# Context conversions moved to the end of each tile's slot, and the projections of the next batch put elsewhere, in a fused GRU, cross-attention and product-key kernel

## The chip, the cores and the metric

One core of one Trainium2 chip runs the whole program. The metric is device time in microseconds (us) of one execution, lower is better; the kernel before takes 416.72 us (median of 3 runs).

## The reference, cut to what matters

The input x has 4 batches of 512 tokens with 256 features (f32), the context 4 batches of 1601 rows. Three residual layers follow one another; the change lies in the second.

```python
x = x + gru(_layernorm(x))            # bidirectional minGRU
x = x + xattn(_layernorm(x), ctx)     # the change lies here
x = x + ffn(_layernorm(x))            # product-key expert layer

# xattn
q = jnp.einsum('bsd,ed->bse', x, Wq)
k = jnp.einsum('btd,ed->bte', context, Wk)
v = jnp.einsum('btd,ed->bte', context, Wv)
dots = jnp.einsum('bse,bte->bst', q, k) * scale
attn = jax.nn.softmax(dots, axis=-1)
out = jnp.einsum('bst,bte->bse', attn, v)
```

## The kernel before

Products keep f32 accuracy by splitting each operand into a high fp32r part and a low one (operand minus high), with three matmuls for each product (`split_products`, lines 75 to 77). Every operand thus needs two steps: ScalarE (ACT) copies it into the high part, then VectorE (DVE) or GpSimd (POOL) subtracts to get the low part.

Attention (`stage_attention`) walks over 16 tiles of 128 tokens, four to a batch, in **slots** g = 0 to 18. At the start of slot g, TensorE (PE) computes the scores of tile g against the context (`scores`, four spans of 402 columns, 24 matmuls). Then come the slot's items, one list for all engines (`at_tile`), each engine doing its own part of each item in the list's order. A name such as P2.3 means kind P, tile 2, part 3:

- **E**: ACT takes the exponential of tile g's scores (lines 806, 809), after DVE has the row maximum (885 to 890).
- **P**: PE transposes probabilities into a bank of PSUM (line 1040), ACT copies the high part (766), DVE subtracts the low part (854). Parts 0 to 2 are four 128x128 blocks, part 3 is one block of 65 columns.
- **A, B**: PE multiplies a pair of tiles' probabilities by the context, upper and lower half of the features (1006 to 1008), parts 0 to 3 as those of P; A waits for the low part of P.
- **V, O, S**: the pair's sum is split (773, 868), multiplied by the value weights, added to x (859), and its moments taken (872).
- **X, Q**: for batch b, PE transposes the normalised tokens (`xn`, made by DVE's `normalise`, line 845; PE line 1030), and multiplies them by the query weights. X4 and X5 feed the queries of the next layer (F).

X, Q, P and O take turns in a **ring of three banks** (`pR`): an item can begin when the item three places ahead of it has been read. In even slots, O's and the first two P's are done between the score spans (marked by `EARLY`).

The context of the next batch comes in **15 pieces per batch**: SP loads piece n into one of four buffers (`raw`) once POOL is through with piece n-4, ACT copies its high part (`piece_high`, line 779), POOL subtracts its low part (line 756, semaphore `piece_lo`). `pieces_at(g)` gives slot g its pieces: four in each of the first three slots of a batch, the last three in the fourth. The first `scores` of a batch wait until all 15 are done (line 974: `pe.wait_ge(piece_lo, PIECES * b)`). ACT does the pieces of slots 0 and 1 behind the slot's items, and those of the later slots ahead of them. ACT, DVE, POOL and PE each work strictly in their program order, so what stands behind a waiting instruction waits too.

Of the kernel before, what the change touches and what calls it, by code (L numbers as in the profile page):

```python
# [11 lines left out]
P = 128  # L12
BATCH, SEQ, D = 4, 512, 256
TOKENS = BATCH * SEQ
TPB = SEQ // P
TILES = TOKENS // P
# [538 lines left out]
def stage_attention(nc, keep, d, ctx, sems):  # L555
# [22 lines left out]
    def at_tile(g):  # L578
        out = []
        for word in (ODD if g % 2 else EVEN).split():  # L580
            kind, _, back = word.partition("-")
            a = g - int(back or 0)
            if 0 <= a < TILES:
                out.append((kind[0], a, int(kind[1:] or 0)))
        if g == 0:
            out += [("X", 1, 0), ("X", 1, 1)]
        if g == 1:
            out = [("P", 0, 0), ("P", 0, 1), ("P", 0, 2), ("E", 1, 0), ("Q", 1, 0), ("P", 0, 3), ("Q", 1, 1)]
        b = (g + 2) // TPB
        if 2 <= b <= BATCH + 1 and (g + 2) % TPB == 0 and g < TILES or g == TILES:  # L590
            b = BATCH + 1 if g == TILES else b
            out.insert(out.index(("A", g - 2, 2)), ("X", b, 0))
            out.insert(out.index(("A", g - 2, 3)), ("X", b, 1))
        b = (g + 1) // TPB
        if 2 <= b < BATCH and (g + 1) % TPB == 0:
            out.insert(out.index(("P", g - 1, 0)), ("Q", b, 0))
            out.insert(out.index(("P", g - 1, 1)), ("Q", b, 1))
        if g == TILES:
            rest = [it for it in out if it[0] not in "EO"]
            out = rest[:2] + [("O", g - 4, 0), ("O", g - 3, 0)] + rest[2:]  # L600
        if g == TILES + 1:
            out = [it for it in out if it[0] in "BV"] + [("F", 0, 0), ("F", 0, 1)]
        if g == TILES + 2:
            out = [("O", g - 4, 0), ("O", g - 3, 0), ("S", g - 4, 0), ("S", g - 3, 0), ("F", 0, 2), ("F", 0, 3)]
        return out
# [2 lines left out]

    def between_scores(g, j):

        if g >= TILES or g % 2 and g > 1:
            return []
        if g == 1:
            return {2: [("P", 0, 0)], 3: [("P", 0, 1)]}.get(j, [])
        return [it for it in SLOTS[g] if it[0] in EARLY and EARLY[it[0]][0] == j and it[2] < EARLY[it[0]][1]]

    def early(g):
# [43 lines left out]
    def pieces_at(g):  # L661

        b, q = g // TPB, -(-PIECES // TPB)
        if b + 1 >= BATCH:
            n = PIECES * (BATCH - 1) + g - TPB * (BATCH - 1)
            return range(n, min(n + 1, len(pieces)))
        return range(b * PIECES + min(q * (g % TPB), PIECES), b * PIECES + min(q * (g % TPB + 1), PIECES))
# [91 lines left out]
    def scalar(act):  # L759

        def high(it):
            n = place[it]
            act.wait_ge(bank_full, n + 1)
            wait_overwrite(act, it)
            to, bank = half(it, 0, n)
            act.activation(to, bank, ACT.Copy).then_inc(bank_high, 1)  # L766

        def values_high(p):

            act.wait_ge(value_mm, 2 * NG * (p + 1))  # L770
            if p >= 1:
                act.wait_ge(bank_full, place[("O", 2 * p - 1, 0)] + 1)
            act.activation(vT[0][:].rearrange("p c n -> p (c n)"), pA[:], ACT.Copy).then_inc(value_high, 1)

        def piece_high(i):
            act.wait_ge(ld_piece[i % RAW], 16 * (i // RAW + 1))
            wait_context(act, i)
            _, raw, hi, _ = pieces[i]
            act.activation(hi, raw(i % RAW), ACT.Copy).then_inc(piece_hi, 1)  # L779

        def query(j):
            if j == 0:
                act.wait_ge(ld_bq, 16)
                act.wait_ge(piece_lo, len(pieces))
            if j < EVICTED:
                act.wait_ge(query_mm, j + 1)
                act.activation(keep["raw"][:, j], pS[:, j], ACT.Identity, bias=bq[:, j:j + 1]).then_inc(query_read, 1)

        act.wait_ge(gru["offset_ready"], LASTB + 1)
        for t in range(TPB):  # L790
            i = TPB + t
            last = act.activation(xn[:, t], x_all[:, i], ACT.Identity, scale=gru["rstd"][:, i:i + 1],
                                  bias=gru["offset"][:, i:i + 1])
        last.then_inc(xn_ready, 1)
        for g in range(TILES + 3):
            if 1 < g < TILES:
                for i in pieces_at(g):
                    piece_high(i)
            for it in SLOTS[g]:
                if it[0] == "E":  # L800
                    act.wait_ge(max_ready, g + 1)
                    if g >= 2:
                        act.wait_ge(bank_full, place[("P", g - 2, NG - 1)] + 1)
                        act.wait_ge(rinv_ready, g - 1)
                    full = (KB - 1) * WIDE
                    act.activation(prob[:, g % 2, 0:full].rearrange("p (b n) -> p b n", n=WIDE),  # L806
                                   pS[:, 0:KB - 1, 0:WIDE], ACT.Exp, bias=nmax[:, g % 2:g % 2 + 1],
                                   scale=ATT_SCALE, accum_out=part[:, g % 2, 0:1]).then_inc(exp_ready, 1)
                    act.activation(prob[:, g % 2, full:CTX], pS[:, KB - 1, 0:CTX - full], ACT.Exp,
                                   bias=nmax[:, g % 2:g % 2 + 1], scale=ATT_SCALE,  # L810
                                   accum_out=part[:, g % 2, 1:2]).then_inc(exp_ready, 1)
                elif it[0] == "F":
                    query(it[2])
                elif it[0] == "V":
                    values_high(it[1] // 2)
                elif it[0] in "XQP":
                    high(it)
            if g <= 1:
                for i in pieces_at(g):
                    piece_high(i)  # L820

    def vector(dve):
        chained = [0]
# [10 lines left out]
        def normalise(b):  # L834

            if b < BATCH:
                dve.wait_ge(root_ready, 1)
            else:
                dve.wait_ge(root3_ready, b - BATCH + 1)
            if b >= 2:  # L840
                dve.wait_ge(bank_full, place[("X", b - 1, DC - 1)] + 1)
            for t in range(TPB):
                i = (b % BATCH) * TPB + t
                mv, by = (mv2, rstd) if b < BATCH else (mv3, rstd3)
                last = dve.tensor_scalar(xn[:, t], x_all[:, i], mv[:, i, 0:1], by[:, i:i + 1],
                                         ALU.subtract, ALU.mult)
            last.then_inc(xn_ready, 1)
# [62 lines left out]
        for g in range(TILES + 3):  # L910
            if 0 <= g - 1 < TILES:
                h = (g - 1) % 2
                dve.wait_ge(exp_ready, 2 * g)
                link(dve.tensor_tensor(rowsum[:, h:h + 1], part[:, h, 0:1], part[:, h, 1:2], ALU.add))
                dve.reciprocal(rinv[:, (g - 1) % TPB:(g - 1) % TPB + 1], rowsum[:, h:h + 1])\
                    .then_inc(rinv_ready, 1)
            if g < TILES:
                row_max(g)
            if g == 0:
                left_moments(2)  # L920
                last_residual(0)
                last_residual(1)
            for it in SLOTS[g]:
                if it in early(g):
                    continue
                if it[0] == "O":
                    output(it[1])
                elif it[0] == "S":
                    new_moments(it[1])
                elif it[0] == "V":  # L930
                    values_low(it[1] // 2)
                elif it[0] in "XQP":
                    low(it)
            if g == 1:
                left_moments(3)
                dve.tensor_scalar(ve[:, 2 * TPB:], mv2[:, 2 * TPB:, 1], LN_EPS, None, ALU.add).then_inc(ve_ready, 1)
            if g >= 1 and g % TPB == 0 and g < TILES:
                normalise(g // TPB + 1)
            if g == TILES - 2:
                normalise(BATCH + 1)  # L940
            if TPB < g < TILES and g % TPB == 3:
                a = g - 3 - TPB
                dve.wait_ge(x3_ready, a + TPB)
                dve.tensor_scalar(ve3[:, a:a + TPB], mv3[:, a:a + TPB, 1], LN_EPS, None, ALU.add)\  # L944
                    .then_inc(ve3_ready, 1)

    def tensor(pe):
        def wait_gates(j):
# [1009 lines left out]
```

## Time and profile before

| | us |
|---|---|
| median of 3 runs (lowest to highest) | 416.72 (416.23 to 417.03) |
| the profiled execution's own time | 416.72 |
| its span, first to last instruction | 414.9 |
| PE busy | 391.7 (94%) |
| DVE, ACT, POOL busy | 300.5, 234.5, 215.9 |

The recurrence layer takes the first 85 us, attention lies from there to about 295 us (slot 0's scores, as the first, still beside the recurrence), and the last layer behind it. A row of the timeline gives start, duration, engine, line, operation, the tile written and the tiles read, the shape, how many instructions it merges, and in square brackets the idle time ahead of it and what ended it. The start of a following matmul lies ahead of the recorded end of the one before, since they are pipelined; the distance between starts is what one costs.

### The profile page before, as it was taken

The page shows a single profiled execution, that of the slowest core. Times are in us where ns is not written, and L with a number is a line of the kernel's source. Part 1 is how long each engine was busy: PE and PEld are TensorE (multiplying, and loading weights), DVE is VectorE, ACT ScalarE, POOL GpSimd, SP SyncE. Part 2 cuts the span into 40 slices and gives each one's busy share as a digit, 9 for nine tenths or more (in the row PEclk, how much of TensorE's full clock was granted, in tenths as well). Part 3 has the DMA queues.
Part 4 walks back from the last instruction along what each step waited for, and adds up shares of the span by engine and source line. Part 5 has one row for each costly group of instructions (what it writes and reads, how often), then busy time and mean ns, then how long its engine had stood idle before and what let it go on. Part 6 is the DMA issues. An engine that isn't in the chain of part 4 may idle for free. (4 is left out here: it accounts for less than half of the span.)

```text
span 414.9 us, 7700 instructions
## 1 busy us (share of the span) xinstructions
PE 391.7 (94%) x2537; PEld 362.7 (87%) x2537; DVE 300.5 (72%) x1096; ACT 234.5 (57%) x511; POOL 215.9 (52%) x208
## 2 busy tenths in 40 slices
PE   2999999999779999999999999999999979999877
PEld 1888888899679999999999999989878979999766
DVE  4889678786634858557675757662785988899996
ACT  3677759354655536444663433352466878677362
POOL 2588999764650524335231210000156777889994
PEclk9999999999989999999999999999999977999999
DMA  7800213004440232204221000000100000000101
GB/s 225 296 0 3 76 56 101 8 12 125 125 113 25 81 101 84 54 13 120 66 69 53 2 2 0 2 2 0 28 1 0 2 1 2 28 26 27 40 27 63
DMA packets 19991, 21.36 MB, mean 51 GB/s; under 512 B 3180, under 2 KB 16624, under 8 KB 19952
## 3 DMA queue, kind: packets, MB, share of 16 engines
q1 hardware_dynamic: 18832, 19.96, 16.4%
q10 hardware_dynamic: 1120, 0.92, 0.7%
q8 instruction: 20, 0.33, 0.3%
q14 instruction: 19, 0.16, 0.1%
HBM read 18.78 MB, written 2.10 MB: 50 GB/s over the span
## 5 line engine op out<-in xcount | busy, mean ns | idle before, releaser
L854 DVE TENSOR_TENSOR att_pTl<-context_pR,att_pTh 128x512 fp32r<-128x512 f32 x64 | 36.9, 587 | 32.5 <-ACT att_pTh L766 32.2
L1213 POOL TENSOR_TENSOR ffn_prod<-ffn_first,ffn_near 128x1024 f32<-128x1024 f32 (+1 forms) x29 | 54.1, 1882 | 2.1 <-DVE ffn_first L1613 2.1
L766 ACT ACTIVATE att_pTh<-context_pR 128x512 fp32r<-128x512 f32 x64 | 32.0, 514 | 38.5 <-PE context_pR L1040 38.5
L806 ACT ACTIVATE att_prob<-keep_pQ,att_nmax 128x1206 f32<-128x1206 f32 x16 | 20.3, 1268 | 43.8 <-DVE att_nmax L890 43.7
L885 DVE TENSOR_REDUCE att_mx<-keep_pQ 128x1 f32<-128x402 f32 x64 | 34.7, 566 | 12.0 <-PE keep_pQ L77 11.7
L1765 PE MATMUL ffn_pT<-keep_ident,ffn_prod 128*128 128x128 f32 x240 | 31.9, 291 | 6.2 <-POOL ffn_prod L1213 3.7
L1765 PEld LDWEIGHTS ffn_pT<-keep_ident,ffn_prod 128*128 128x128 f32 x240 | 30.0, 153 | 8.6 <-DVE ffn_hT L1644 4.8
L1006 PE MATMUL context_pA<-att_pTh,context_cNh 128*128 128x256 f32 (+1 forms) x104 | 31.7, 305 | 4.8 <-DVE att_pTl L854 4.8
L223 POOL TENSOR_TENSOR gru_z<-gru_z,gru_g 128x512 f32<-128x512 f32 x16 | 28.7, 1795 | 7.8 <-DVE gru_g L428 6.9
L741 POOL TENSOR_TENSOR keep_rstd<-att_ve,keep_mhalf 128x4 f32<-128x4 f32 x3 | 3.0, 1006 | 56.6 <-DVE att_ve L944 56.6
L1040 PE MATMUL context_pR<-keep_ident,att_prob 128*128 128x128 f32 (+1 forms) x208 | 32.0, 273 | 0.5 <-DVE att_pTl L854 0.5
L1006 PE MATMUL context_pA<-att_pTh,att_cNh 128*128 128x256 f32 (+1 forms) x104 | 30.9, 297 | 0.0
L1575 DVE MAX8 ffn_top<-ffn_e 128x8 f32<-128x32 f32 x256 | 29.2, 177 | 0.7 <-issue 0.3
L1007 PE MATMUL context_pA<-att_pTl,context_cNh 128*128 128x256 f32 (+1 forms) x104 | 29.6, 285 | 0.0
L1008 PE MATMUL context_pA<-att_pTh,context_cNl 128*128 128x256 f32 (+1 forms) x104 | 29.6, 285 | 0.0
L1008 PE MATMUL context_pA<-att_pTh,att_cNl 128*128 128x256 f32 (+1 forms) x104 | 29.0, 279 | 0.0
L1007 PE MATMUL context_pA<-att_pTl,att_cNh 128*128 128x256 f32 (+1 forms) x104 | 29.0, 279 | 0.0
L1040 PEld LDWEIGHTS context_pR<-keep_ident,att_prob 128*128 128x128 f32 (+1 forms) x208 | 24.9, 141 | 2.0 <-DVE att_pTl L854 0.7
L75 PE MATMUL keep_pQ<-gru_xTh,gru_wh 128*128 128x512 f32 x62 | 26.6, 429 | 0.0
L756 POOL TENSOR_TENSOR att_cNl<-keep_raw,att_cNh 128x512 fp32r<-128x512 f32 (+1 forms) x14 | 16.4, 1207 | 19.0 <-ACT att_cNh L779 19.0
L398 DVE TENSOR_TENSOR_SCAN gru_hT<-gru_c,gru_z 128x512 f32<-128x512 f32 x16 | 23.5, 1470 | 2.5 <-POOL gru_z L223 2.5
L1006 PEld LDWEIGHTS context_pA<-att_pTh,context_cNh 128*128 128x128 f32 (+1 forms) x104 | 20.3, 195 | 5.1 <-DVE att_pTl L854 5.1
(323 smaller groups left out, 1283.8 us busy)
## 6 DMA issues: line engine op xcount, KB each, us to landing
keep_raw<-in_ctxT SPq DMA_DIRECT2D x24, 256.0 KB, 2.7
keep_raw<-in_ctx SPq DMA_DIRECT2D x24, 256.0 KB, 2.8
out<-keep_x SPq DMA_DIRECT2D x16, 128.0 KB, 1.7
keep_x<-in_x SPq DMA_DIRECT2D x3, 512.0 KB, 10.5
gru_wout<-in_W_out SPq DMA_DIRECT2D x1, 512.0 KB, 8.5
keep_raw<-in_fWq SPq DMA_DIRECT2D x2, 256.0 KB
keep_raw<-in_ctxT SPq DMA_DIRECT2D x8, 32.5 KB, 3.9
keep_raw<-in_ctx SPq DMA_DIRECT2D x4, 65.0 KB
```

The source lines that it names most:

```text
L75: pe.matmul(out, lh, rh, start=(i == 0), stop=False)
L223: pool.tensor_tensor(z[:, n % ZB], z[:, n % ZB], g[:, u % 2], ALU.mult).then_inc(zg_ready, 1)
L766: act.activation(to, bank, ACT.Copy).then_inc(bank_high, 1)
L854: dve.tensor_tensor(to, bank, half(it, 0, n)[0].bitcast(F32), ALU.subtract).then_inc(bank_free, 1)
L885: last = dve.tensor_reduce(mx[:, h, j:j + 1], pS[:, j, 0:min(SPANS[j][1], CTX) - SPANS[j][0]], AX.X, ALU.max)
L1006: pe.matmul(out, l[0], r[0], start=(kt == 0), stop=False)
L1007: pe.matmul(out, l[0], r[1], start=False, stop=False)
L1008: last = pe.matmul(out, l[1], r[0], start=False, stop=(kt == CT - 1))
L1040: last = pe.transpose(bank[0:rows, m * P:(m + 1) * P], prob[:, a % 2, kt * P:kt * P + rows], ident[:])
L1213: return eng.tensor_tensor(prod[:, i % PB, a:b].rearrange("p h (i j) -> p h i j", j=KEYS), (factor if factor is not None else first[:, n % ...
L1575: ins = dve.max(top[:, n % 2, t, h, a:a + 2 * TOPK], e[:, n % 2, t, h, half * KEYS:(half + 1) * KEYS])
L1765: last = pe.matmul(pW[:, i % 2, c * P:(c + 1) * P], prod[:, i % PB, h, c * P:(c + 1) * P], ident[:], start=(h == 0), stop=(c == 0 and h == ...
```

## The change

The items stay the same; where they stand is changed:

- ACT now does the pieces of every slot behind all of the slot's items.
- Slot 1 does its first two P's behind all the scores of the slot, and E1 comes ahead of them; before, P0.0 and P0.1 stood between the score spans and E1 behind them.
- X and Q of batches 2 and 3 go from slots 6 and 7 (10 and 11) to the ends of slots 5 and 6 (9 and 10).
- X4 goes from slot 14 to the head of slot 16, X5 from slot 16 into slot 17, and DVE's normalising for them from slots 12 and 14 to the ends of slots 15 and 16.

```diff
@@ -582,24 +582,22 @@
             a = g - int(back or 0)
             if 0 <= a < TILES:
                 out.append((kind[0], a, int(kind[1:] or 0)))
+        b = g // TPB + 1
         if g == 0:
             out += [("X", 1, 0), ("X", 1, 1)]
         if g == 1:
-            out = [("P", 0, 0), ("P", 0, 1), ("P", 0, 2), ("E", 1, 0), ("Q", 1, 0), ("P", 0, 3), ("Q", 1, 1)]
-        b = (g + 2) // TPB
-        if 2 <= b <= BATCH + 1 and (g + 2) % TPB == 0 and g < TILES or g == TILES:
-            b = BATCH + 1 if g == TILES else b
-            out.insert(out.index(("A", g - 2, 2)), ("X", b, 0))
-            out.insert(out.index(("A", g - 2, 3)), ("X", b, 1))
-        b = (g + 1) // TPB
-        if 2 <= b < BATCH and (g + 1) % TPB == 0:
-            out.insert(out.index(("P", g - 1, 0)), ("Q", b, 0))
-            out.insert(out.index(("P", g - 1, 1)), ("Q", b, 1))
+            out = [("E", 1, 0), ("P", 0, 0), ("P", 0, 1), ("Q", 1, 0), ("P", 0, 2), ("Q", 1, 1), ("P", 0, 3)]
+        if 2 <= b < BATCH and g % TPB == 1:
+            out += [("X", b, 0), ("X", b, 1)]
+        if 2 <= b < BATCH and g % TPB == 2:
+            out += [("Q", b, 0), ("Q", b, 1)]
         if g == TILES:
-            rest = [it for it in out if it[0] not in "EO"]
-            out = rest[:2] + [("O", g - 4, 0), ("O", g - 3, 0)] + rest[2:]
+            out = [("X", BATCH, 0), ("O", g - 4, 0), ("P", g - 1, 0), ("X", BATCH, 1), ("O", g - 3, 0), ("P", g - 1, 1),
+                   ("S", g - 4, 0), ("S", g - 3, 0), ("P", g - 1, 2), ("A", g - 2, 0), ("P", g - 1, 3), ("A", g - 2, 1),
+                   ("A", g - 2, 2), ("A", g - 2, 3)]
         if g == TILES + 1:
-            out = [it for it in out if it[0] in "BV"] + [("F", 0, 0), ("F", 0, 1)]
+            out = [("B", g - 3, 0), ("B", g - 3, 1), ("X", BATCH + 1, 0), ("B", g - 3, 2), ("X", BATCH + 1, 1),
+                   ("B", g - 3, 3), ("V", g - 3, 0), ("F", 0, 0), ("F", 0, 1)]
         if g == TILES + 2:
             out = [("O", g - 4, 0), ("O", g - 3, 0), ("S", g - 4, 0), ("S", g - 3, 0), ("F", 0, 2), ("F", 0, 3)]
         return out
@@ -608,10 +606,8 @@
 
     def between_scores(g, j):
 
-        if g >= TILES or g % 2 and g > 1:
+        if g >= TILES or g % 2:
             return []
-        if g == 1:
-            return {2: [("P", 0, 0)], 3: [("P", 0, 1)]}.get(j, [])
         return [it for it in SLOTS[g] if it[0] in EARLY and EARLY[it[0]][0] == j and it[2] < EARLY[it[0]][1]]
 
     def early(g):
@@ -793,9 +789,7 @@
                                   bias=gru["offset"][:, i:i + 1])
         last.then_inc(xn_ready, 1)
         for g in range(TILES + 3):
-            if 1 < g < TILES:
-                for i in pieces_at(g):
-                    piece_high(i)
+            left = list(pieces_at(g)) if g < TILES else []
             for it in SLOTS[g]:
                 if it[0] == "E":
                     act.wait_ge(max_ready, g + 1)
@@ -815,9 +809,8 @@
                     values_high(it[1] // 2)
                 elif it[0] in "XQP":
                     high(it)
-            if g <= 1:
-                for i in pieces_at(g):
-                    piece_high(i)
+            for i in left:
+                piece_high(i)
 
     def vector(dve):
         chained = [0]
@@ -934,15 +927,15 @@
             if g == 1:
                 left_moments(3)
                 dve.tensor_scalar(ve[:, 2 * TPB:], mv2[:, 2 * TPB:, 1], LN_EPS, None, ALU.add).then_inc(ve_ready, 1)
-            if g >= 1 and g % TPB == 0 and g < TILES:
+            if g >= 1 and g % TPB == 0 and g // TPB + 1 < BATCH:
                 normalise(g // TPB + 1)
-            if g == TILES - 2:
-                normalise(BATCH + 1)
             if TPB < g < TILES and g % TPB == 3:
                 a = g - 3 - TPB
                 dve.wait_ge(x3_ready, a + TPB)
                 dve.tensor_scalar(ve3[:, a:a + TPB], mv3[:, a:a + TPB, 1], LN_EPS, None, ALU.add)\
                     .then_inc(ve3_ready, 1)
+            if TILES - 1 <= g <= TILES:
+                normalise(BATCH + g - TILES + 1)
 
     def tensor(pe):
         def wait_gates(j):
```

What stands in a row on ACT around slots 1 and 2, before. Here `keep_xT0h` is X1, `att_qT1h` Q1, `att_pTh` P (65x128 is a part 3), `att_prob` E, and `att_cTh1`, `att_cNh1` are pieces (batch 1's context).

```order
L806 ACTIVATE att_prob,att_part<-keep_pQ,att_nmax 128x1206
L809 ACTIVATE att_prob,att_part<-keep_pQ,att_nmax 128x395
L766 ACTIVATE att_qT1h<-context_pR 128x512
L766 ACTIVATE att_pTh<-context_pR 65x128
L766 ACTIVATE att_qT1h<-context_pR 128x512
L779 ACTIVATE att_cTh1<-keep_raw 128x512 x3
L779 ACTIVATE att_cTh1<-keep_raw 128x65
L779 ACTIVATE att_cNh1<-keep_raw 128x512 x4
L766 ACTIVATE att_pTh<-context_pR 128x4x128 x3
L806 ACTIVATE att_prob,att_part<-keep_pQ,att_nmax 128x1206
L809 ACTIVATE att_prob,att_part<-keep_pQ,att_nmax 128x395
L766 ACTIVATE att_pTh<-context_pR 65x128
```

And after:

```order
L762 ACTIVATE att_pTh<-context_pR 128x4x128 x2
L762 ACTIVATE att_qT1h<-context_pR 128x512
L762 ACTIVATE att_pTh<-context_pR 128x4x128
L762 ACTIVATE att_qT1h<-context_pR 128x512
L762 ACTIVATE att_pTh<-context_pR 65x128
L775 ACTIVATE att_cTh1<-keep_raw 128x512 x3
L775 ACTIVATE att_cTh1<-keep_raw 128x65
L762 ACTIVATE att_pTh<-context_pR 128x4x128 x3
L800 ACTIVATE att_prob,att_part<-keep_pQ,att_nmax 128x1206
L803 ACTIVATE att_prob,att_part<-keep_pQ,att_nmax 128x395
L762 ACTIVATE att_pTh<-context_pR 65x128
L775 ACTIVATE att_cNh1<-keep_raw 128x512 x4
```

The four pieces `att_cNh1` of slot 2 stood ahead of P1.0 to P1.2 and now stand behind E2 and P1.3; the two rows of E1, which stood behind three P's, now stand directly ahead of these rows.

ACT around the end of slot 3, the last of batch 0, before (`att_vTh` is V0, `context_cTh0` the first pieces of batch 2's context):

```order
L779 ACTIVATE att_cNh1<-keep_raw 128x512 x2
L779 ACTIVATE att_cNh1<-keep_raw 65x256
L806 ACTIVATE att_prob,att_part<-keep_pQ,att_nmax 128x1206
L809 ACTIVATE att_prob,att_part<-keep_pQ,att_nmax 128x395
L766 ACTIVATE att_pTh<-context_pR 128x4x128 x3
L773 ACTIVATE att_vTh<-context_pA 128x512
L766 ACTIVATE att_pTh<-context_pR 65x128
L779 ACTIVATE context_cTh0<-keep_raw 128x512 x3
```

And after:

```order
L800 ACTIVATE att_prob,att_part<-keep_pQ,att_nmax 128x1206
L803 ACTIVATE att_prob,att_part<-keep_pQ,att_nmax 128x395
L762 ACTIVATE att_pTh<-context_pR 128x4x128 x3
L769 ACTIVATE att_vTh<-context_pA 128x512
L762 ACTIVATE att_pTh<-context_pR 65x128
L775 ACTIVATE att_cNh1<-keep_raw 128x512 x2
L775 ACTIVATE att_cNh1<-keep_raw 65x256
L762 ACTIVATE att_pTh<-context_pR 128x4x128 x3
```

The last three pieces of batch 1's context (`att_cNh1` x2 and 65x256) stood ahead of E3, a whole slot before slot 4's scores need them; now they stand behind P2.3, the last item of slot 3. The same holds for slots 7 and 11.

DVE around the step from slot 15 to slot 16, before (`att_vTl` is V12, the 65x128 row P14.3, the `keep_x` row O12 and O13; X4 and the normalising for X5 stood one slot earlier):

```order
L854 TENSOR_TENSOR att_pTl<-context_pR,att_pTh 128x4x128 x3
L868 TENSOR_TENSOR att_vTl<-context_pA,att_vTh 128x512
L854 TENSOR_TENSOR att_pTl<-context_pR,att_pTh 65x128
L944 TENSOR_SCALAR att_ve3<-keep_mv3 128x4
L914 TENSOR_TENSOR att_rowsum<-att_part 128x1
L915 RECIPROCAL att_rinv<-att_rowsum 128x1
L854 TENSOR_TENSOR att_pTl<-context_pR,att_pTh 128x4x128 x2
L859 SCALAR_TENSOR_TENSOR keep_x<-context_pR,att_rinv,keep_x 128x256 x2
```

And after (`att_xn` is the normalising for X4, `keep_xT0l` X4):

```order
L847 TENSOR_TENSOR att_pTl<-context_pR,att_pTh 128x4x128 x3
L861 TENSOR_TENSOR att_vTl<-context_pA,att_vTh 128x512
L847 TENSOR_TENSOR att_pTl<-context_pR,att_pTh 65x128
L935 TENSOR_SCALAR att_ve3<-keep_mv3 128x4
L838 TENSOR_SCALAR att_xn<-keep_x,keep_mv3,keep_rstd3 128x256 x4
L907 TENSOR_TENSOR att_rowsum<-att_part 128x1
L908 RECIPROCAL att_rinv<-att_rowsum 128x1
L847 TENSOR_TENSOR keep_xT0l<-context_pR,keep_xT0h 128x512
L852 SCALAR_TENSOR_TENSOR keep_x<-context_pR,att_rinv,keep_x 128x256
L847 TENSOR_TENSOR att_pTl<-context_pR,att_pTh 128x4x128
L847 TENSOR_TENSOR keep_xT0l<-context_pR,keep_xT0h 128x512
L852 SCALAR_TENSOR_TENSOR keep_x<-context_pR,att_rinv,keep_x 128x256
```

The normalising for X4 now stands directly ahead of X4 itself, which is the first item that PE meets in slot 16.

## Rows read from the trace of the kernel before

**Rows 1.** The page: busy us and share, instructions; granted clock by slice

```profile
PE 391.7 (94%) x2537; PEld 362.7 (87%) x2537; DVE 300.5 (72%) x1096; ACT 234.5 (57%) x511; POOL 215.9 (52%) x208
PEclk9999999999989999999999999999999977999999
```

**Rows 2.** Timeline of PE, slot 2: A0.0's first matmul (columns as told above)

```profile
116.27 0.58 PE L1006 MATMUL context_pA<-att_pTh,context_cNh 128*128 128x256 f32 x1 [4.83 <-DVE att_pTl L854]
```

**Rows 3.** Timeline of ACT, slots 1 and 2

```profile
106.34 1.82 ACT L779 ACTIVATE att_cTh<-keep_raw 128x512 fp32r<-128x512 f32 x4
...
110.84 0.63 ACT L779 ACTIVATE att_cNh<-keep_raw 128x512 fp32r<-128x512 f32 x1 [2.67 <-DMA keep_raw<-in_ctx]
...
114.91 1.55 ACT L766 ACTIVATE att_pTh<-context_pR 128x512 fp32r<-128x512 f32 x3
```

**Rows 4.** Windows: stretch, length, busy of PE, PEld, DVE, ACT, POOL; clock, DMA, GB/s

```profile
116.27:119.06 2.79, 2.79 (x13) 2.79 (x14) 1.93 (x5) 1.55 (x4) 0.74 (x1) 0.50 0.65 172
257.91:260.90 2.99, 2.99 (x28) 2.99 (x27) 2.65 (x9) 2.46 (x6) 0.00 (x0) 1.00 0.00 0
...
341.40:344.80 3.40, 3.20 (x15) 3.20 (x16) 3.26 (x32) 3.37 (x9) 0.93 (x2) 0.50 0.02 5
```

**Rows 5.** Timeline of DVE, slots 1 and 2

```profile
107.27 1.39 DVE L897 BATCH_NORM_STATS2 att_stats<-keep_x 128x6 f32<-128x256 f32 x4
...
110.38 1.52 DVE L885 TENSOR_REDUCE att_mx<-keep_pQ 128x1 f32<-128x402 f32 x3
115.52 1.29 DVE L854 TENSOR_TENSOR att_pTl<-context_pR,att_pTh 128x512 fp32r<-128x512 f32 x2 [3.62 <-ACT att_pTh L766]
```

**Rows 6.** Timeline of PE: P0.2, then Q1.0, and slot 2's first scores

```profile
102.08 0.60 PE L1040 MATMUL context_pR<-keep_ident,att_prob 128*128 128x128 f32 x4
102.44 0.48 PE L75 MATMUL context_pR<-keep_xT0h,keep_Mh 128*128 128x512 f32 x1
...
105.59 0.35 PE L75 MATMUL keep_pQ<-context_cTh,keep_qT0h 128*128 128x402 f32 x1
```

**Rows 7.** Timeline of PE, slot 3: last matmul of the scores

```profile
126.71 0.34 PE L77 MATMUL keep_pQ<-context_cTh,keep_qT0l 128*128 128x396 f32 x1
```

**Rows 8.** Timeline of ACT: E3, P2.0, later P2.3 and next pieces

```profile
128.08 1.27 ACT L806 ACTIVATE att_prob<-keep_pQ,att_nmax 128x1206 f32<-128x1206 f32 x1 [6.95 <-DVE att_nmax L890]
...
129.90 0.59 ACT L766 ACTIVATE att_pTh<-context_pR 128x512 fp32r<-128x512 f32 x1
...
133.60 0.27 ACT L766 ACTIVATE att_pTh<-context_pR 65x128 fp32r<-65x128 f32 x1
133.76 1.82 ACT L779 ACTIVATE context_cTh<-keep_raw 128x512 fp32r<-128x512 f32 x4
```

**Rows 9.** Timeline of DVE, slot 3: the low part of P2.0

```profile
130.53 0.69 DVE L854 TENSOR_TENSOR att_pTl<-context_pR,att_pTh 128x512 fp32r<-128x512 f32 x1 [2.48 <-ACT att_pTh L766]
```

**Rows 10.** Timeline of PE: P2.3, and the first scores of slot 4

```profile
132.78 0.27 PE L1040 MATMUL context_pR<-keep_ident,att_prob 128*65 128x128 f32 x1
132.81 0.43 PE L75 MATMUL keep_pQ<-att_cTh,att_qT1h 128*128 128x402 f32 x1
```

**Rows 11.** Timeline of POOL: last three pieces (batch 1), first four (batch 2)

```profile
120.38 3.23 POOL L756 TENSOR_TENSOR att_cNl<-keep_raw,att_cNh 128x512 fp32r<-128x512 f32 x3 [3.37 <-ACT att_cNh L779]
134.47 4.08 POOL L756 TENSOR_TENSOR context_cTl<-keep_raw,context_cTh 128x512 fp32r<-128x512 f32 x4 [10.86 <-ACT context_cTh L779]
```

**Rows 12.** Timeline of DVE, slots 14 to 16

```profile
264.61 1.37 DVE L845 TENSOR_SCALAR att_xn<-keep_x,keep_mv,keep_rstd 128x256 f32<-128x256 f32 x4
...
274.24 0.69 DVE L854 TENSOR_TENSOR att_pTl<-context_pR,att_pTh 128x512 fp32r<-128x512 f32 x1 [1.16 <-ACT att_pTh L766]
...
275.65 0.16 DVE L944 TENSOR_SCALAR att_ve<-keep_mv 128x4 f32<-128x4 f32 x1
```

**Rows 13.** Timeline of PE, slots 15 and 16: P14.3 with P15.0, and P15.2

```profile
273.78 0.71 PE L1040 MATMUL context_pR<-keep_ident,att_prob 128*65 128x128 f32 x5
...
277.54 0.60 PE L1040 MATMUL context_pR<-keep_ident,att_prob 128*128 128x128 f32 x4
```

## The prediction, made blind

> **What bounds the kernel now.** I read the page first. PE is busy for 94% of the span and has the full clock in all but three of the 40 slices [rows 1]. In attention, from 120 to 260 us, the windows leave PE no idle time at all; there, only a new wait of PE or fewer PE instructions can move the end, and the instructions are the same. So I looked for PE's idle stretches. The timeline shows one large one in attention: A0.0 starts at 116.27 after 4.83 us, released by DVE's low part of P1.0 [rows 2]. That was late because ACT was: it did pieces from 106.34 on, waited for a DMA ahead of the piece at 110.84, and came to P1.0's high part only at 114.91 [rows 3]. Behind the idle stretch PE ran at half clock (1.2 GHz): 13 matmuls in 2.79 us, where a stretch of the same kind at full clock (2.4 GHz) has 28 in 2.99 [rows 4]. At 2.99 / 28 = 0.107 us each, 13 of them take 1.4 us, so this cost **1.4 us** more. The change goes for these 6.2 us. What it does elsewhere is the question.
>
> **Slots 1 and 2.** Four pieces no longer stand ahead of P1.0 on ACT, so ACT's wait for the DMA holds nobody. What is late next? In slot 1, P0.2 needs the bank of P0.0 back. Before, P0.0 was read during the scores; now it comes behind E1. The scores of slot 1 end without the two P's between them at 102.08 - 2 x 0.36, about 101.3 [rows 6]. In slot 3, where E also comes first, the last score matmul starts at 126.71 and ends its turn 0.2 later, E starts at 128.08, the next P on ACT at 129.90 and its low part at 130.53 [rows 7, 8, 9]: 1.2 + 1.8 + 0.6 us. PE follows a low part's start by 116.27 - 115.52 = 0.75 us [rows 2, 5]. So P0.2 can start at 101.3 + 4.4 = 105.7. PE has done P0.0, P0.1 and Q1.0 (the time from 102.44 to 105.59 holds both Q's and P0.3, 1.5 for one Q) by 103.5, and waits 2.2 us. With P0.2, Q1.1 and P0.3 behind it, slot 2 begins at about 107.8 instead of 105.59 [rows 6]. DVE comes 2.1 us later as well: its moments start at 109.4 instead of 107.27, and the three maxima behind them, 3.1 us on, at 112.5; they end at 114.0 [rows 5], then comes P1.0. A0.0 starts at 114.75 instead of 116.27, which is -1.5, and the half clock behind a remaining wait of only some 1.3 us should not come: -1.4. **Sum -2.9 us.** Bounds: -6.2 if nothing new is late, 0 if DVE is later still.
>
> **The last three pieces of a batch.** This is the term that decides. At the end of slots 3, 7 and 11 PE goes from P2.3 straight to the next batch's scores, 132.78 and 132.81 [rows 10], which need all 15 pieces. Before, the last three were through at 120.38 + 3.23 = 123.61 [rows 11], 9 us ahead. Now ACT takes them only behind P2.3, and ACT can't do P2.3 ahead of PE's transpose at 132.78, the last thing PE does before it needs the pieces. ACT starts P2.3 at 133.60 (V0 stands ahead) and the next piece at 133.76 [rows 8], 0.98 us behind PE's P2.3; at the ends of slots 7 and 11 that distance is the same. POOL starts 0.71 later, at 134.47, and three such subtractions take 3.23 us [rows 11] (3.22 and 3.23 at the other two). So PE gets its release 0.98 + 0.71 + 3.23 = 4.92 us behind P2.3's start, where it now goes on after 0.03: **4.9 us of idle PE, three times, 14.7 us.** Nothing covers it: no item stands between. The order of POOL and of SP's loads is unchanged, and the buffers are filled long before (SP waits for POOL alone, four pieces back), so no DMA is added. Bounds for one: 3.2 if ACT's part were hidden, 5.6 if POOL is slowed as in its four-piece row (4.08 for four) by DVE.
>
> **The clock behind each wait.** The idle time of 4.83 us was followed by a half-clock stretch that cost 1.4. A wait of 4.9 us is as long, so I take **1.4 each, 4.2 us**. Bounds: 0, if the stretch falls into the idle time, and 3.1, from the last layer, where the clock is at half level for two such stretches in a row (the second is 341.40 to 344.80 [rows 4]).
>
> **X and Q of batches 2 and 3.** They cost PE the same matmuls. At the ends of slots 5 and 9, X's second half needs the bank of P4.2, whose low part in the like place starts 274.24 - 273.78 = 0.46 us behind PE's part 3 [rows 12, 13]. So PE resumes at 0.46 + 0.75 = 1.2, where X.0 is done after 0.4: 0.8 of waiting, less two changes between transposes and matmuls saved. **0.6 each, 1.3 us** (0 to 2). Q at the ends of slots 6 and 10 finds its banks free.
>
> **Slot 16.** PE meets X4 first and needs its normalised tokens. DVE reaches them behind the small row at 275.65 and takes 1.37 us [rows 12], so X4 starts 275.7 + 1.4 + 0.05 - 273.78 = 3.35 us behind P14.3, instead of P15.0 at once. From there, to P15.2, lie X4 (2 x 0.36), O12 and O13 (0.78 each) and P15.0 and P15.1 (0.36 each), 3.0 us, and some 0.55 of waiting for banks: P15.2 starts at 6.9, before at 277.54 - 273.78 = 3.76 [rows 13]. Of the 3.1 us, 0.8 is X4's own work, which leaves slot 14: **+2.3 us**. Bounds 1, if DVE is ahead, and 3.7, with a half clock behind it. X5 in slot 17 stands between B's, its tokens ready one slot earlier; nothing.
>
> **The sum**, against the profiled execution's own time of 416.72 us (span 414.9 and 1.8 around it; it equals the median): 416.7 - 2.9 + 14.7 + 4.2 + 1.3 + 2.3 = **436.3 us**.
>
> A rule that speaks against this weight: the Trainium skill, Perfetto Trace Analysis, section Identifying the Most-Contended Engine, finds the engine to care for by occupancy, and ACT (57%) and POOL (52%) are far from it here. By that rule moving their work is free, and the sum would have only the PE-side terms; it is the third rival below.
>
> **The rivals.** (1) The clock stays full behind the new waits: 436.3 - 4.2 = **432.1**. For it: 1.2 GHz was granted only once in attention. Against: that was behind the only wait of this length. (2) The clock costs the larger bound at the three boundaries: 436.3 + 3 x 1.7 = **441.4**. For it: the longer low stretch in the last layer. Against: the work there is mostly small matmuls and transposes, here it is long ones. (3) The conversions are hidden, say because ACT's part 3 and V run ahead: 416.7 - 2.9 + 1.3 + 2.3 = **417.4**. It would need ACT to start the last pieces 4.9 us before PE's P2.3 ends; the program order on ACT forbids it. (4) The other side: the wait at A0.0 goes with its half clock, and the waits at boundaries, in slot 1 and at X4 do not come: 416.7 - 4.8 - 1.4 = **410.5**. The one mechanism is ACT freed from waiting for a DMA, and it decides if POOL is through with a batch's last piece before PE's part 3. POOL's busy share (52%) leaves room, but not at that place. (5) The waits come but are shorter than 3.5 us each, as bounded above: some **428**.
>
> **How the numbers follow.** Forecast 436.3 with chance 0.62; (1) 0.14; (2) 0.14; (5) 0.06; (3) 0.02; (4) 0.02. The range goes from 431, below (1) by 1.1 for the smaller bounds of X and slot 16, to 442, above (2), and leaves out (3), (4) and (5). Faster or slower by over 0.2% (0.8 us, about what a measurement can tell): slower 0.96, same 0.02, faster 0.02.
>
> **What would show it.** Right: PE waits of about 4.9 us, released by POOL's line for pieces, ahead of the first scores of slots 4, 8 and 12; half clock behind them; the wait at A0.0 down from 4.83 to 1 to 2 us, and a new wait of about 2 us ahead of P0.2; X4 waiting some 3.3 us for DVE. Wrong: no idle PE ahead of slots 4, 8 and 12, or other releasers. The last layer should be the same length to within 1.5 us. The forecast falls if ACT or POOL can be seen at the last three pieces before PE's part 3 has begun.

## The result, and the profile after

| | before | changed |
|---|---|---|
| median of 6 runs, us | 416.48 (415.53 to 417.05) | 439.1 (435.96 to 439.74) |
| the profiled execution's own time | 416.72 | 441.99 |
| its span | 414.9 | 440.2 |

The changed kernel is slower: ratio **1.053** (95% interval 1.0494 to 1.0565), 22.6 us between the medians. The forecast was 436.3 (431 to 442). The profiled execution is the slowest of the changed kernel's runs, 2.9 us above its median; the rows below are from it.

The page of the changed kernel, its first line and the clock by slice; the same two lines of before stand in [rows 1]:

```profile
PE 401.5 (91%) x2537; PEld 372.1 (85%) x2537; DVE 304.0 (69%) x1096; ACT 234.8 (53%) x511; POOL 216.8 (49%) x208
...
PEclk9999999999998999969999699997999998899999
```

PE has the same 2537 matmuls and weight loads. It was idle for 414.9 - 391.7 = 23.2 us before and is for 440.2 - 401.5 = 38.7 now, 15.5 more; its busy time grew by 9.8, since matmuls at half clock last longer. The clock line had one dent in attention before and has four now: the 8, the 6, the 6 and the 7 in the middle, three of them at the starts of slots 4, 8 and 12.

Who PE waited for, in total, how often, and the longest (the changed kernel's waits in attention):

```profile
PE keep_pQ L75 <- issue: 14.1, 3, 4.7
...
PE context_pR L1023 <- DVE att_xn L838: 3.2, 1, 3.2
...
PE context_pR L1033 <- DVE att_pTl L847: 2.0, 1, 2.0
PE context_pR L1023 <- DVE att_pTl L847: 1.0, 2, 0.5
```

14.1 us in three waits ahead of scores: those are the boundaries of the batches. The view names "issue", so it finds no releaser for them; which wait it is has to be read from the neighbours. Here is the end of slot 3 in the changed kernel, on PE (P2.3, then the first scores of slot 4), ACT (P2.3, then the last three pieces) and POOL, three answers of the timeline:

```profile
130.72 0.27 PE L1033 MATMUL context_pR<-keep_ident,att_prob 128*65 128x128 f32 x1
135.70 0.67 PE L75 MATMUL keep_pQ<-att_cTh,att_qT1h 128*128 128x402 f32 x1 [4.70 <-issue]
```

```profile
131.54 0.27 ACT L762 ACTIVATE att_pTh<-context_pR 65x128 fp32r<-65x128 f32 x1
131.70 1.45 ACT L775 ACTIVATE att_cNh<-keep_raw 128x512 fp32r<-128x512 f32 x3
```

```profile
132.40 3.19 POOL L752 TENSOR_TENSOR att_cNl<-keep_raw,att_cNh 128x512 fp32r<-128x512 f32 x3 [7.84 <-ACT att_cNh L775]
```

ACT starts the pieces 0.98 us behind PE's P2.3, POOL 0.70 later, POOL ends at 135.59, PE starts at 135.70. Before, PE went on 0.03 us behind P2.3 [rows 10]; now it is 4.98, so a boundary costs 4.95.

The starts of the first scores of the slots, and of the last layer's first transposes, taken from PE's timeline, divide the difference of the profiled executions (us):

| stretch | before | changed | difference |
|---|---|---|---|
| to slot 1 | 96.72 | 97.49 | +0.8 |
| slots 1 and 2 | 25.80 | 22.97 | -2.8 |
| slot 3 | 10.29 | 15.24 | +4.95 |
| slots 4 to 7 | 47.89 | 54.89 | +7.0 |
| slots 8 to 11 | 47.92 | 56.38 | +8.5 |
| slots 12 to 14 | 34.91 | 36.01 | +1.1 |
| slots 15 to 18 | 34.63 | 40.44 | +5.8 |
| last layer | 116.74 | 116.78 | 0.0 |

The sum is 25.3, the whole difference of the spans (414.9 and 440.2). The first row is no effect of the edit that can be seen: over all eleven profiles of this case slot 1 starts between 96.0 and 97.8 us, whatever the kernel.

The windows of the changed kernel behind its waits (length; busy us and count of PE, PEld, DVE, ACT, POOL; granted clock; DMA share, GB/s):

```profile
108.30:111.70 3.40, 3.40 (x12) 3.08 (x12) 2.03 (x7) 2.47 (x6) 1.24 (x2) 0.55 0.00 0
135.70:139.10 3.40, 3.40 (x11) 3.37 (x12) 0.58 (x1) 0.00 (x0) 0.00 (x0) 0.57 0.35 103
190.60:197.40 6.80, 6.80 (x27) 6.76 (x28) 1.82 (x4) 0.00 (x0) 0.85 (x1) 0.55 0.18 47
246.97:253.77 6.80, 6.80 (x31) 6.71 (x32) 2.12 (x4) 0.00 (x0) 0.87 (x1) 0.68 0.18 48
296.70:302.90 6.20, 6.20 (x31) 6.20 (x32) 3.06 (x6) 1.91 (x4) 0.70 (x1) 0.53 0.00 0
```

A granted clock near 0.5 is the 1.2 GHz level. It came behind all three boundaries, behind the wait for X4 (slot 16) and, at 108.3, some 2 us behind the new wait ahead of P0.2. The same slots with and without it give its price: slot 4 takes 13.20 us against 11.85 before (+1.35), slot 8 14.59 against 11.83 (+2.8), slot 12 13.80 against 11.88 (+1.9). The stretch of slot 12 cost less than that of slot 8 because about 2.5 us of it lay in the wait itself, against 0.8 (the granted clock is 0.58 from 244.0 to 246.97 us and 0.85 from 188.0 to 190.6). Most of the spread goes with the clock too: 435.96 us at a mean of 0.976, 437.57 at 0.969, 441.99 (the profiled one) at 0.961. Not all of it does, as another run at 0.961 took 439.57 us.

Slots 1 and 2 in the changed kernel, PE, with the one wait that is left there (P0.2), and DVE:

```profile
101.97 1.03 PE L1033 MATMUL context_pR<-keep_ident,att_prob 128*128 128x128 f32 x8
106.35 0.66 PE L1033 MATMUL context_pR<-keep_ident,att_prob 128*128 128x128 f32 x4 [1.95 <-DVE att_pTl L847]
...
115.70 0.36 PE L999 MATMUL context_pA<-att_pTh,context_cNh 128*128 128x256 f32 x1
```

```profile
112.54 0.15 DVE L907 TENSOR_TENSOR att_rowsum<-att_part 128x1 f32<-128x1 f32 x1
...
114.66 1.29 DVE L847 TENSOR_TENSOR att_pTl<-context_pR,att_pTh 128x512 fp32r<-128x512 f32 x2 [0.33 <-ACT att_pTh L762]
```

A0.0 at 115.70 has no idle time ahead of it, where it had 4.83 [rows 2]: its operand was ready at 114.66 + 0.75 = 115.4. At the other end, DVE's normalising and X4, which waits for it:

```profile
295.10 0.15 DVE L935 TENSOR_SCALAR att_ve<-keep_mv 128x4 f32<-128x4 f32 x1
295.16 1.37 DVE L838 TENSOR_SCALAR att_xn<-keep_x,keep_mv,keep_rstd 128x256 f32<-128x256 f32 x4
```

```profile
293.22 0.27 PE L1033 MATMUL context_pR<-keep_ident,att_prob 128*65 128x128 f32 x1
296.68 1.08 PE L1023 MATMUL context_pR<-keep_ident,att_xn 128*128 128x128 f32 x4 [3.19 <-DVE att_xn L838]
```

### The profile page after: what moved, and what is told of

Read it like the earlier page. It is cut to its first block and busy times, and to the rows that moved or that the text cites. A ratio compares the mean times of both kernels' runs of the same rounds, so it can differ in the third digit from the quotient of the medians.

```text
span 440.2 us, 7700 instructions
## 1 busy us (share of the span) xinstructions
PE 401.5 (91%) x2537; PEld 372.1 (85%) x2537; DVE 304.0 (69%) x1096; ACT 234.8 (53%) x511; POOL 216.8 (49%) x208
## 5 line engine op out<-in xcount | busy, mean ns | idle before, releaser
L847 DVE TENSOR_TENSOR att_pTl<-context_pR,att_pTh 128x512 fp32r<-128x512 f32 x64 | 36.8, 587 | 38.5 <-ACT att_pTh L762 38.3
L1758 PEld LDWEIGHTS ffn_pT<-keep_ident,ffn_prod 128*128 128x128 f32 x240 | 29.0, 149 | 9.0 <-DVE ffn_hT L1637 4.8
L223 POOL TENSOR_TENSOR gru_z<-gru_z,gru_g 128x512 f32<-128x512 f32 x16 | 29.6, 1850 | 8.8 <-DVE gru_g L428 8.8
L75 PE MATMUL keep_pQ<-att_cTh,att_qT1h 128*128 128x402 f32 (+1 forms) x64 | 24.2, 378 | 9.4 <-issue 9.4
L752 POOL TENSOR_TENSOR att_cTl<-keep_raw,att_cTh 128x512 fp32r<-128x512 f32 (+1 forms) x16 | 15.4, 995 | 32.0 <-ACT att_cTh L775 32.0
L999 PE MATMUL context_pA<-att_pTh,context_cNh 128*128 128x256 f32 (+1 forms) x104 | 30.8, 296 | 0.0
L75 PE MATMUL keep_pQ<-context_cTh,keep_qT0h 128*128 128x402 f32 (+1 forms) x64 | 24.2, 378 | 4.7 <-issue 4.7
```

Source lines behind the costliest of these rows:

```text
L75: pe.matmul(out, lh, rh, start=(i == 0), stop=False)
L223: pool.tensor_tensor(z[:, n % ZB], z[:, n % ZB], g[:, u % 2], ALU.mult).then_inc(zg_ready, 1)
L752: pool.tensor_tensor(lo, raw(i % RAW), hi.bitcast(F32), ALU.subtract).then_inc(piece_lo, 1)
L847: dve.tensor_tensor(to, bank, half(it, 0, n)[0].bitcast(F32), ALU.subtract).then_inc(bank_free, 1)
L999: pe.matmul(out, l[0], r[0], start=(kt == 0), stop=False)
L1758: last = pe.matmul(pW[:, i % 2, c * P:(c + 1) * P], prod[:, i % PB, h, c * P:(c + 1) * P], ident[:], start=(h == 0), stop=(c == 0 and h == ...
```

## The experiments

Theory W: the last three pieces of a batch, now behind the last item of their slot, hold PE at each boundary, and half clock follows. The rivals were that the moved items (X, Q, E, P) cost the time (F), that the half clock has another cause (C), and that it costs nothing (N). Ratios are to the kernel before on the same chip, with 95% intervals. The runs are from several chips, on which the kernel before took 416.5 to 417.7 us, so a difference of medians between two kernels ("less than the changed kernel" below) can be off by 1 us for that alone.

**The pieces alone.** Everything else as in the kernel before.

```diff
-            if 1 < g < TILES:
-                for i in pieces_at(g):
-                    piece_high(i)
             for it in SLOTS[g]:
...
-            if g <= 1:
+            if g < TILES:
                 for i in pieces_at(g):
                     piece_high(i)
```

> The kernel before with one part of the change alone: ACT does the pieces of slots 2 and up behind the slot's items. Theory W (the last three pieces of a batch hold PE): waits of 4.7 us ahead of the first scores of slots 4, 8 and 12 (14.1 us), the wait of 4.83 us at A0.0 gone with its half clock (-6.2), and half clock behind the new waits as in the changed kernel's profile (1.4 + 2.8 + 1.9 = 6.0). 416.5 - 6.2 + 14.1 + 6.0 = 430.4 us. Rival F (the conversions are free to move and the loss is due to the moved X, Q, E and P): 416.5 - 6.2 = 410.3 us, no idle PE at slots 4, 8 and 12.

Measured: 430.91 us, ratio 1.0315 (1.0284 to 1.0346). F, which asked for 410.3, falls. PE's waits in this kernel:

```profile
PE keep_pQ L75 <- issue: 14.1, 3, 4.7
...
PE context_pA L1003 <- DVE att_pTl L851: 1.1, 1, 1.1
```

The three waits are the same 14.1 us, and A0.0 still waits 1.1 us for DVE, where I had expected none.

**All but the pieces.** The changed kernel with the pieces of slots 2 and up ahead of the items.

```diff
             left = list(pieces_at(g)) if g < TILES else []
+            if g > 1:
+                for i in left:
+                    piece_high(i)
+                left = []
```

> The changed kernel with all pieces placed as before (slots 2 and up ahead of the items): what the moved E, P, X and Q do alone. Theory: slot 1 costs 2.0 us of waiting for P0.0's bank, the wait at A0.0 stays 3 to 5 us with its half clock (1.4), X at the ends of slots 5 and 9 costs 0.7 each, slot 16 costs 2.3 plus a half clock of 2.7: 416.5 + 2.0 + 1.4 + 5.0 - 1.0 = 424 us. Rival (the moved items are free, or gain): 417 us or less.

Measured: 425.85 us, ratio 1.0201 (1.0152 to 1.0251). The moved items are no gain by themselves; they cost 2.0%. With the pieces alone (+3.15%) the two halves add up to 5.2%, the whole is 5.3%. PE waits here 3.9 us at A0.0, 3.2 at X4 and 1.9 at P0.2.

**The last three pieces ahead again.** This undoes the one thing that W blames.

```diff
             left = list(pieces_at(g)) if g < TILES else []
+            if g % TPB == TPB - 1:
+                for i in left:
+                    piece_high(i)
+                left = []
```

> The changed kernel with the pieces of slots 3, 7 and 11 (the last three of a batch) ahead of the slot's items again, all else as changed. Theory W: the waits at slots 4, 8 and 12 go (14.1 us) and the half clock behind them (6.0): 439.1 - 20.1 = 419.0 us. Rival C (the half-clock stretches in the later batches have another cause, such as the moved X and Q): only 14.1 us go, 425.0 us, and low granted clock is still seen near slots 8 and 12.

Measured: 419.74 us, ratio 1.0048 (1.003 to 1.0066). That is 19.4 us less than the changed kernel, 20.1 expected; C (425.0) falls. There is no idle time ahead of the scores of slots 4, 8 and 12, and the only low granted clock in attention is 3.4 us behind X4's wait. Not all of the 19.4 us is therefore W's: the half clock behind P0.2's wait did not come in this profile either (1.15 us, see below), while slots 4 to 11 take 3.2 us more than before the change, where the moved X and Q account for 1.4.

**A smaller dose.** The same pieces behind the second P of their slot.

```diff
                 elif it[0] in "XQP":
                     high(it)
+                if g % TPB == TPB - 1 and it[0] == "P" and it[2] == 1:
+                    for i in left:
+                        piece_high(i)
+                    left = []
```

> The changed kernel with the last three pieces of a batch behind the second P of their slot (P2.1) instead of behind the last item. A dose: ACT is through with P2.1 at 129.3 in the changed kernel's profile, against 131.7 with P2.3, so POOL is through 2.4 us earlier and PE waits 2.3 us in place of 4.7 at each of the three places: 7.2 us less, and if half clock follows the length of the wait some 3 us less for it: 439.1 - 10 = 429 us. Rival 1: a wait of 2.3 us still brings the whole half clock, 439.1 - 7.2 = 431.9 us. Rival 2: the pieces now hold P2.2 and V2 on ACT, and what is won at the boundary is lost at the next P or O, 435 us or more.

Measured: 428.07 us, ratio 1.0261 (1.0205 to 1.0316), 11.0 us less than the changed kernel. Its POOL and PE at the end of slot 3:

```profile
128.59 3.19 POOL L752 TENSOR_TENSOR att_cNl<-keep_raw,att_cNh 128x512 fp32r<-128x512 f32 x3 [5.11 <-ACT att_cNh L775]
```

```profile
129.40 0.27 PE L1037 MATMUL context_pR<-keep_ident,att_prob 128*65 128x128 f32 x1
131.88 0.42 PE L75 MATMUL keep_pQ<-att_cTh,att_qT1h 128*128 128x402 f32 x1 [2.21 <-DVE att_pTl L851]
```

POOL ends at 131.78 and PE starts at 131.88; the releaser named is DVE's last low part, but that ended at 131.36, and PE follows POOL's end by 0.10 us, as it does in the changed kernel (0.11): the wait is for the pieces. The wait follows the place of the pieces: 4.70 at the end, 2.21 two P's earlier, none ahead of the items. Behind these shorter waits the half clock came once out of three times in the profiled execution (3.4 us, at slot 4), which fits that more was gained than 3 x 2.5.

**The wait filled with work.** PE repeats scores of the batch before ahead of its wait for the pieces; they are overwritten.

```diff
             if b >= 1 and t == 0:
+                pe.wait_ge(exp_ready, 2 * g - 1)
+                old = (b - 1) % 2
+                for _ in range(4):
+                    split_products(pe, pS[:, 0, 0:WIDE], [
+                        (tuple(q[:, k, 0:P] for q in qT[old]),
+                         (cTh[old][:, k, 0:WIDE], cTl[old][:, k, 0:WIDE])) for k in range(DC)])
                 pe.wait_ge(piece_lo, PIECES * b)
```

> The changed kernel, and PE does four spans of scores of the batch before once more (24 matmuls of 402 columns, 4.4 us, overwritten by the scores that follow) just ahead of the wait for the last pieces of a batch. The wait is filled with work, the pieces come no earlier. Theory W+K (idle time lowers the clock, and half clock behind each wait costs 6.0 us in all): idle of 0.3 us at slots 4, 8 and 12, granted clock 1.0 behind them, 439.1 - 6.0 = 433.1 us. Rival N (half clock is not due to the idle time, or costs nothing): 439 us, with the same low stretches.

Measured: 433.26 us, ratio 1.036 (1.0321 to 1.0399), 5.8 us less than the changed kernel although PE does 72 matmuls more. The pieces come as late as before; what went is the half clock. First POOL as the releaser that the trace now can name, then windows behind the three boundaries (columns as above):

```profile
134.64 0.45 PE L75 MATMUL keep_pQ<-att_cTh,att_qT1h 128*128 128x402 f32 x1 [0.25 <-POOL att_cNl L752]
```

```profile
134.64:138.10 3.46, 3.46 (x23) 3.46 (x23) 1.42 (x3) 0.00 (x0) 0.00 (x0) 1.00 0.36 98
188.25:195.10 6.85, 6.85 (x45) 6.76 (x46) 3.48 (x7) 1.09 (x2) 0.91 (x1) 1.00 0.19 53
241.94:248.80 6.86, 6.86 (x46) 6.78 (x46) 3.50 (x7) 1.09 (x2) 0.91 (x1) 1.00 0.16 46
```

PE gets 45 matmuls into 6.85 us where the changed kernel has 27 in 6.80. The three slots take 11.87, 11.88 and 11.86 us, where they took 13.20, 14.59 and 13.80: 6.0 us less in all, as forecast. So PE's idle time brings the half clock there, and N falls. The 5.8 us between the medians are not this alone, as in this profile the half clock behind P0.2 is gone too, with the same wait of 1.95 us ahead of it, and that behind X4 is half as long.

**Slot 16 as before.** X4 and X5 in slots 14 and 16, with their normalising in slots 12 and 14 (the diff shows the normalising only).

```diff
...
-            if g >= 1 and g % TPB == 0 and g // TPB + 1 < BATCH:
+            if g >= 1 and g % TPB == 0 and g < TILES:
                 normalise(g // TPB + 1)
...
-            if TILES - 1 <= g <= TILES:
-                normalise(BATCH + g - TILES + 1)
+            if g == TILES - 2:
+                normalise(BATCH + 1)
```

> The changed kernel with X4, X5 and their normalising where they stood before (slots 14 and 16, behind slots 12 and 14). Theory: the wait of 3.19 us ahead of X4 goes, and with it the half clock behind it (2.7 us of 6.8 us at half clock): 439.1 - 5.0 = 434.1 us. Rival: half clock stays there for another reason, 439.1 - 2.3 = 436.8 us.

Measured: 434.87 us, ratio 1.042 (1.0359 to 1.0481), 4.2 us less. In its profile the stretch from slot 15 to the last layer is 34.65 us, as before the change (34.63), and the half clock there is gone too. The runs go from 432.88 to 436.44 with the clock at the boundaries, which is why 4.2 and the expected 5.0 can't be told apart.

**Slot 1 as before.** P0.0 and P0.1 between the score spans, E1 behind P0.2.

```diff
-            out = [("E", 1, 0), ("P", 0, 0), ("P", 0, 1), ("Q", 1, 0), ("P", 0, 2), ("Q", 1, 1), ("P", 0, 3)]
+            out = [("P", 0, 0), ("P", 0, 1), ("P", 0, 2), ("E", 1, 0), ("Q", 1, 0), ("P", 0, 3), ("Q", 1, 1)]
...
+        if g == 1:
+            return {2: [("P", 0, 0)], 3: [("P", 0, 1)]}.get(j, [])
```

> The changed kernel with slot 1 as before (P0.0 and P0.1 between the score spans, E1 behind three P's). Theory: the wait of 1.95 us ahead of P0.2 goes, and the half clock of 3.4 us that came 2 us behind it (1.0 to 1.5 us): 439.1 - 3.3 = 435.8 us. Rival: freed PE waits as much at A0.0 for DVE instead (P1.0's low part comes no earlier), 438.5 us.

Measured: 436.09 us, ratio 1.0449 (1.04 to 1.0497), 3.0 us less. The rival's wait at A0.0 is there in part, 1.1 us, but slots 1 and 2 together take 20.6 us against 23.0 in the changed kernel. This profile holds something else of use: X4 waits its 3.19 us as in the changed kernel, and no half clock follows.

**Only the useful part.** In the kernel before, slot 2's pieces go behind its items, and nothing else.

```diff
-            if 1 < g < TILES:
+            if 2 < g < TILES:
...
-            if g <= 1:
+            if g <= 2:
```

> The kernel before, and only the four pieces of slot 2 go behind that slot's items; nothing else is changed. It is the part of the change that takes the DMA wait from ahead of P1.0, without the rest. Theory: the wait of 4.83 us at A0.0 and the half clock behind it go and nothing is late next, since the last three pieces stay ahead of slot 3's items: 416.5 - 6.2 = 410.3 us, faster than both kernels. Rival D: the pieces of slot 2 come so late that the loads of the last three aren't there when ACT meets them ahead of E3, which makes PE wait in slot 3: 416.5 - 6.2 + 3 = 413 us or more.

Measured: **410.45 us, ratio 0.9825 (0.9799 to 0.9851)**, faster than both kernels. That is 7.2 us less than the kernel before on the same chip, 6.2 expected. A0.0 still waits 1.1 us for DVE, but without half clock behind it:

```profile
PE context_pA L1006 <- DVE att_pTl L854: 1.1, 1, 1.1
```

The last three pieces now follow hard on the four of slot 2, as POOL shows (seven in a row, done at 125.4, before the scores of slot 4 at 128.16), so there is just room enough:

```profile
117.20 8.21 POOL L756 TENSOR_TENSOR att_cNl<-keep_raw,att_cNh 128x512 fp32r<-128x512 f32 x7 [4.57 <-ACT att_cNh L779]
```

**Three parts undone at once.** The last three pieces ahead, slot 1 and slot 16 as before; it is the edits shown above together.

> The changed kernel with three of its parts undone at once: the last three pieces ahead of the slot's items, slot 1 as before, X4 and X5 as before. What is left of the change is the pieces of slots 2, 4, 5, 6, 8, 9, 10 and 12 to 15 behind the items, and X and Q of batches 2 and 3 at the ends of slots 5, 6, 9 and 10. Theory (the terms add up, and the moved X and Q cost 0.5 to 0.7 us at each of two places): 419.7 - 3.0 - 4.2 = 412.5 us, some 1 to 2 us above the kernel in which only slot 2's pieces are moved (410.45 us). Rival (the parts cover one another, so that undoing one after another gives less): 415 us or more.

Measured: 414.0 us, ratio 0.9943 (0.9921 to 0.9965). It is 1.5 us above the sum of the terms and 3.6 above the kernel with slot 2 alone. Slots 4 to 11 take 98.8 us in its profile, against 95.8 in the other, and the moved X and Q explain 1.4 of the 3.0. Its ACT in slot 7 shows what else is there, the last three pieces of batch 2, then E7:

```profile
171.43 0.63 ACT L779 ACTIVATE context_cNh<-keep_raw 128x512 fp32r<-128x512 f32 x1 [2.40 <-DMA keep_raw<-in_ctx]
172.78 0.98 ACT L779 ACTIVATE context_cNh<-keep_raw 128x512 fp32r<-128x512 f32 x2 [0.73 <-DMA keep_raw<-in_ctx]
173.66 1.25 ACT L808 ACTIVATE att_prob<-keep_pQ,att_nmax 128x1206 f32<-128x1206 f32 x1
```

With slot 6's four pieces (then Q) at that slot's end and slot 7's three at its start, ACT meets pieces whose loads wait for POOL, and E7 stands behind them: it starts 2.0 us behind DVE's maximum (171.67), where it followed at once before. The low parts of P6 come late and PE waits 0.3 us at P6.3 in slot 7 and 0.55 at P10.3 in slot 11. That is Rival D of the run above, in another place; these two waits are 0.9 of the 1.6 us that X and Q leave, and the rest stays open.

## Why the prediction was right, and which of its steps were off

- **Slots 1 and 2**: forecast -2.9, measured -2.8, which is partly luck, since two of the parts missed and nearly cancel. The wait at P0.2 was 1.95 (2.2 forecast), but half clock came behind it, which the sum had at nothing. Its price can be read from two kernels with the same slots 1 and 2 and full clock there (the last three pieces ahead, and the filled wait): 21.8 us against 23.0, so 1.15. And the wait of 1.3 at A0.0 did not come, with or without the half clock. With the last three pieces ahead, at full clock, A0.0 follows P1.2 by 0.69 us where it takes 0.35 without a wait, so it was late by only 0.3:

```profile
113.15 0.60 PE L1037 MATMUL context_pR<-keep_ident,att_prob 128*128 128x128 f32 x4
113.84 0.38 PE L1003 MATMUL context_pA<-att_pTh,context_cNh 128*128 128x256 f32 x1
```

  What had shortened it is DVE's sum of the row, which I had carried over with its old duration. Before the change it took 1.08 us, in the changed kernel 0.15 (the row at 112.54 above) and in the kernel just shown 0.14. The row of before:

```profile
109.18 1.08 DVE L914 TENSOR_TENSOR att_rowsum<-att_part 128x1 f32<-128x1 f32 x1
```

  What sets the length of this small operation no experiment shows. In the profile of the kernel with the pieces behind P2.1 it took 0.52 us and ended at 131.80, together with POOL's last subtraction (131.77). With slot 1 undone the wait at A0.0 is 1.1.
- **The last three pieces**: forecast 4.9 us each, measured 4.95 (0.98 + 0.70 + 3.19, and 0.11 to PE's start). Shown by three kernels that differ only in where these pieces stand: 439.1, 428.07, 419.74 us with waits of 4.7, 2.2 and 0.
- **The clock behind each wait**: forecast 1.4 each, 4.2 in all; in the profiled execution 1.35, 2.8 and 1.9, so 6.0, and the same three slots give 6.0 back with the wait filled. The mechanism was right, its size too small: I took the one half-clock stretch in attention (3.4 us) as typical, while two of these three lasted 6.8. The longer stretch of the last layer was the upper bound (3.1 each), and the measured prices run from the one to near the other.
- **X and Q**: forecast +0.6 at each of two places. Slots 4 to 7 are 7.0 us longer, less the boundary (4.95) and the clock (1.35): 0.7.
- **Slot 16**: forecast +2.3, measured 5.8 from slot 15 on, less the 0.8 by which slot 14 became shorter: 5.0. X4 starts 3.46 us behind P14.3 (3.35 forecast; 3.19 of it idle). The kernel with slot 1 as before has this wait and full clock behind it, and there the same sum gives 3.1: 38.5 us from slot 15 on, P15.2 7.6 us behind P14.3 where 6.9 was forecast, since the items from X4 to P15.2 take 0.6 longer than added up. The other 1.9 us are the half clock, granted for about 6.8 us; it was put into the bound and left out of the sum. With slot 16 undone alone, 4.2 us come back.
- **The last layer**: forecast unchanged to within 1.5 us, measured 0.04.

By the measured terms the profiled execution comes to 416.7 + 0.8 - 2.8 + 14.9 + 6.0 + 1.4 + 5.0 = 442.0, as recorded, 5.7 us above the forecast. Of these, 3.7 are half clock that the sum had too small or not at all (1.8 at the boundaries, 1.9 at slot 16), 0.8 the other work of slot 16, 0.8 the time ahead of slot 1, and 0.4 the rest; the half clock in slots 1 and 2 does not show, as the missing wait at A0.0 makes up for it. The median, 2.8 us above the forecast, is lower than the profiled execution, and half clock is granted for less time in most runs. The sign, the place and the price of the main term were right.

The rule that I weighed goes by how busy an engine is (the Trainium skill, Perfetto Trace Analysis, Identifying the Most-Contended Engine). The profile agrees that PE, at 94%, is the engine whose time counts. But ACT (57%) and POOL (52%) are far from full, and yet the order of their work moved PE's end by 13.2 us in the kernel in which nothing but pieces was moved (430.91, against 417.66 for the kernel before on the same chip).

## What to carry to other kernels

A producer with spare time still has deadlines: before moving its work "behind everything else", find the first consumer of the last piece and count the chain to it, here 0.98 + 0.70 + 3.19 us that nothing covered. Move only the piece that stands in the way (slot 2's, where a DMA wait blocked the next tile) and leave those with a near deadline; that gave 410.45 us where moving all gave 439.1. Price a new PE wait of some microseconds at more than its length (by 0 to 2.8 us here), and try harmless matmuls in it if it can't be removed (5.8 us less here).

## What the runs showed of the hardware

The same wait brings different stretches of half clock (1.2 GHz). Waits of 4.7 us in one execution were followed by 3.4, 6.8 and 6.8 us of it. The wait of 3.19 us ahead of X4 brought 6.8 us in the changed kernel's profile, 3.4 in that of the kernel with the last three pieces ahead, and none in that of the kernel with slot 1 as before. The wait of 1.95 us ahead of P0.2 brought 3.4 us in four of the six profiles that have it and none in two; those of 2.2 us brought it once in three. Those of 1.1 us at A0.0 brought none in four profiles. So one kernel's runs lie 6 us apart (435.96 to 441.99), with the granted clock from 0.976 to 0.961, and a short experiment must not read a difference of 2 us between single runs as the effect of an edit.
